# Attention on eight cores: order of the uses and scores, three banks for first scores, one bank for the sum over keys

### What is the reference?

```python
q = jax.nn.elu(q) + 1
k = jax.nn.elu(k) + 1
rot_q = apply_rope(q)
rot_k = apply_rope(k)
attn_num = jnp.einsum('bhid,bhjd->bhij', rot_q, rot_k)
attn_denom = jnp.einsum('bhid,bhjd->bhij', q, k)
attn_weights = attn_num / attn_denom
out = jnp.einsum('bhij,bhjd->bhid', attn_weights, v)
out = out.transpose(0, 2, 1, 3).reshape(B, N, D)
return out @ w_out + b_out
```

### What does the change do?

Four things change in the attention.

- TensorE's order in step k was use of the `r_m` pair of turn k-2, score into `ps_l` of turn k+1, use of the `r_l` pair of turn k-2, score of turn k+2. Now both uses come first and both scores after them.
- `ps_first` has three banks in place of two. The scores are still made two turns ahead, so a score waits for the restored reciprocal of three turns before it, not two.
- `ps_g` has one bank in place of two. The first use of round n waits for the rotation of round n-1, not n-2.
- VectorE rotates in turn 1 of a round, not 2, and copies `ps_second` right after the restored reciprocal, ahead of the rotation and of the other work of the turn.

```diff
 LAG = 2
-ROTATE_TURN, PROJECT_TURN = 2, 3
-
-M_BANKS = 2
+ROTATE_TURN, PROJECT_TURN = 1, 3
+
+M_BANKS, M_AHEAD = 3, 2
...
-        ps_g = ctx.enter_context(nc.psum_tensor("ps_g", [P, 2, BLK], F32))
+        ps_g = ctx.enter_context(nc.psum_tensor("ps_g", [P, BLK], F32))
...
-                    if n >= 2:
-
-                        pe.wait_ge(gq_ready, n - 1)
+                    if n >= 1:
+
+                        pe.wait_ge(gq_ready, n)
...
-            for k in range(-M_BANKS, len(TURNS) + LAG):
+            for k in range(-M_AHEAD, len(TURNS) + LAG):
 
                 if k >= LAG:
                     use_m(k - LAG)
+                    use_l(k - LAG)
                 if -1 <= k < len(TURNS) - 1:
                     l_score(k + 1)
-                if k >= LAG:
-                    use_l(k - LAG)
-                if k + M_BANKS < len(TURNS):
-                    m_score(k + M_BANKS)
+                if k + M_AHEAD < len(TURNS):
+                    m_score(k + M_AHEAD)
...
                 nc.vector.tensor_tensor(r_m[:, k % M_SLOTS, 1, :], product[:, k % L_SLOTS, :],
                                         ps_first[:, k % M_BANKS, :], ALU.mult).then_inc(second_inverted, 1)
+                if k + 2 < len(TURNS):
+                    copy_second(k + 2)
                 n, i = TURNS[k]
                 if i == ROTATE_TURN and n >= 1:
                     rotate(n - 1)
...
-                if k + 2 < len(TURNS):
-                    copy_second(k + 2)
```

More of the change, by code:

```diff
@@ L737, in use @@
                         pe.wait_ge(kv_ready, KV_PIECES * (n + 1))
-                    if n >= 2:
-                        pe.wait_ge(gq_ready, n - 1)
+                    if n >= 1:
+                        pe.wait_ge(gq_ready, n)
                 for a in range(2):
-                    last = nc.tensor.matmul(ps_g[a * KV:(a + 1) * KV, n % 2, :], kv[:, hp, a, j, :], r[:, a, :],
+                    last = nc.tensor.matmul(ps_g[a * KV:(a + 1) * KV, :], kv[:, hp, a, j, :], r[:, a, :],
                                             start=j == 0, stop=j == SEQ_TILES - 1)
@@ L863, in rotate @@
                     dve.wait_ge(projected, n - GQ_SLOTS + 1)
-                nc.vector.tensor_tensor(gq[:, n % GQ_SLOTS, :], ps_g[:, n % 2, :], rq_rep[:, n % 2, :],
+                nc.vector.tensor_tensor(gq[:, n % GQ_SLOTS, :], ps_g[:], rq_rep[:, n % 2, :],
                                         ALU.mult).then_inc(gq_ready, 1)
```

### Where does the old version spend its time?

One profiled execution on the slowest core, in us unless ns is written; L12 is line 12 of the kernel. 1 busy time (PEld: TensorE's weight loads), 2 busy tenths in 40 slices (PEclk: granted clock), 3 DMA queues, 4 the chain that ended last, 5 costly groups with the idle time before them and its releaser, 6 DMA issues. The chain is left out here.

```text
span 345.9 us, 4509 instructions; the slowest of 8 cores (337.5 to 345.9 us)
## 1 busy us (share of the span) xinstructions
PE 315.1 (91%) x1451; PEld 130.5 (38%) x1451; DVE 236.5 (68%) x536; ACT 242.6 (70%) x313; POOL 123.2 (36%) x119
## 2 busy tenths in 40 slices
PE   5896599998799999999899999999999799889995
PEld 2353112222132232231222332333353798654465
DVE  3695767763666676678877878796379477856733
ACT  2561789996699999998999998898378202611760
POOL 0151656656346556444344334334144102000000
PEclk9675589999899999999999999999999899989999
DMA  6566689672010000010000000010000000000001
GB/s 133 144 138 151 184 182 317 175 209 87 30 32 1 30 32 14 17 32 30 1 32 30 0 32 30 1 31 2 0 0 2 0 2 1 0 2 0 2 2 30
DMA packets 17786, 18.51 MB, mean 54 GB/s; under 512 B 2401, under 2 KB 14178, under 8 KB 17762
## 3 DMA queue, kind: packets, MB, share of 16 engines
q1 hardware_dynamic: 17762, 18.21, 19.5%
HBM read 13.23 MB, written 4.98 MB: 53 GB/s over the span
## 5 line engine op out<-in xcount | busy, mean ns | idle before, releaser
L683 POOL TENSOR_TENSOR r_m<-r_m,r_l 128x512 f32<-128x512 f32 x64 | 81.7, 1276 | 104.4 <-ACT r_l L823 104.4
L823 ACT ACTIVATE r_l<-r_l 128x1536 f32<-128x1536 f32 (+2 forms) x65 | 94.5, 1456 | 0.0
L846 DVE COPY r_m<-ps_second 128x512 f32<-128x512 f32 x64 | 44.3, 691 | 42.8 <-PE ps_second L710 38.5
L742 PE MATMUL ps_g<-r_m,kv 128*64 128x512 f32 x256 | 70.1, 626 | 0.0
L742 PE MATMUL ps_g<-r_l,kv 128*64 128x512 f32 x256 | 70.1, 626 | 0.0
L808 ACT ACTIVATE r_l<-ps_l 128x1024 f32<-128x1024 f32 x64 | 64.5, 1008 | 1.0 <-PE ps_l L710 1.0
L814 ACT ACTIVATE r_l<-r_l 128x512 f32<-128x512 f32 x64 | 40.3, 629 | 24.7 <-DVE r_l L854 24.6
L885 DVE TENSOR_TENSOR r_m<-r_l,ps_first 128x512 f32<-128x512 f32 x64 | 43.7, 683 | 6.1 <-ACT r_l L823 6.0
L854 DVE TENSOR_TENSOR r_l<-r_m,ps_first 128x512 f32<-128x512 f32 x64 | 44.0, 687 | 2.2
L710 PE MATMUL ps_first<-qk_st 64*128 64x512 bf16 x64 | 25.5, 398 | 12.9 <-DVE r_m L885 5.5
L710 PEld LDWEIGHTS ps_first<-qk_st 64*128 64x128 bf16 x64 | 5.9, 93 | 66.5 <-issue 65.2
(11 more groups left out here) (167 smaller groups left out, 321.8 us busy)
## 6 DMA issues: line engine op xcount, KB each, us to landing
rq_rep<-rq_scr SPq DMA_DIRECT2D x16, 256.0 KB, 3.3
qk_st<-qk_scr SPq DMA_DIRECT2D x3, 512.0 KB, 8.2
qk_scr<-parts SPq DMA_DIRECT2D x2, 672.0 KB, 4.8
qk_st<-qk_scr SPq DMA_DIRECT2D x1, 1024.0 KB, 7.6
qk_st<-qk_scr SPq DMA_DIRECT2D x6, 128.0 KB, 2.3
qk_st<-qk_scr SPq DMA_DIRECT2D x3, 256.0 KB, 4.3
qk_scr<-parts SPq DMA_DIRECT2D x2, 384.0 KB, 8.6
qk_scr<-parts SPq DMA_DIRECT2D x3, 224.0 KB, 5.7
```

The lines of the kernel that those rows point to most:

```text
L683: nc.gpsimd.tensor_tensor(r, r, product[:, k % L_SLOTS, :], ALU.mult).then_inc(first_inverted, 1)
L742: last = nc.tensor.matmul(ps_g[a * KV:(a + 1) * KV, n % 2, :], kv[:, hp, a, j, :], r[:, a, :], start=j == 0, stop=j == SEQ_TILES - 1)
L823: nc.scalar.activation(r, r, ACT.Exp, scale=-1.0).then_inc(inverted, 1)
L846: nc.vector.tensor_copy(r_m[:, k % M_SLOTS, 0, :], ps_second[:]).then_inc(second_copied, 1)
```

### What were the times without the change?

| what | value |
|---|---|
| time, median of 3 runs | 346.66 us (343.5 to 349.72) |
| profiled execution's own time | 347.71 us |
| its span, slowest core | 345.9 us (cores 337.5 to 345.9) |
| PE busy in the span | 315.1 us, 91% |
| ACT busy | 242.6 us, 70% |
| DVE busy | 236.5 us, 68% |
| POOL busy | 123.2 us, 36% |

### Faster or slower?

The kernel now needs 2.1% more time.

The changed kernel takes 353.87 us (median of 4 runs) where the kernel before takes 347.33: the ratio is 1.0209, with a 95% interval of 1.0145 to 1.0273. It is slower by about 2%.

A forecast was written before the change was run, and what follows sets the result against it. The prediction took TensorE to bound the attention. It summed 346.7 us, plus about 15 of stalls at the single bank, less 4 for the third first-score bank and earlier copy, to 357.5 us, range 350 to 363.

The forecast's parts named there:

- That TensorE bounds the attention, at 3.08 us a turn with a tile: Attention, 100 to 140 us: TensorE busy all 40 us, ScalarE 37.86; a turn takes 3.08 us with a tile, 2.66 without.
- That one bank adds a stall of score, copy and rotation: Round changes, single `ps_g` bank: a 2.2 us chain against TensorE's 0.62 to 1.46 us of work; stall about 1.5, 1.1 or 0.7.
- The stalls' total of 15 us: The 15 round changes: stalls of 0.7 to 1.5 us each, about 15 us in all, nearly all on TensorE's path.
- the three rounds without projection: Three round changes without projected tiles: stalls of 0.8 us each, as ScalarE's 2.84 against 2.66 us leaves 0.7 slack a round.
- The first stall: One of the 15 round changes, put at a stall of 1.5 us.
- the three with two tiles: Three round changes with two projected tiles for TensorE between the uses: stalls of 0.7 us each.
- Reordering removes no matmul: TensorE's new order of uses and scores: claimed to remove no matmul; no gain in time was given for it.
- The third bank of first scores and the earlier copy, together put at 4 us: Third `ps_first` bank gives back 3.3 us of reciprocal waits; earlier copy clears VectorE's other work before a score; both 4 us.
- 346.7 + 15 - 4: Whole kernel: 346.7 us, plus 15 of stalls, less 4 for the third bank and earlier copy, given as 357.5 us.
- a third of the 15 us: The part of the round-change stalls that stays if they mostly fall into slack, for a time of about 347 us.
- The way the prediction named to the other side: Stalls mostly fall into slack, as uncoupled ScalarE and VectorE let TensorE run light turns at 2.66 us after each; about 347 us.

### Why the prediction's range held, and which of its steps did not

The kernel became slower because the single PSUM bank of the r x kv sum makes TensorE wait at each of the 15 changes of round, until VectorE has copied a score and then rotated the old sum. These waits are 20.3 to 21.1 us on every core when no late load is added, and 28.2 us on the slowest core of the changed kernel, where one is. They eat up more than the new order of the uses and scores gives back. Four runs of altered kernels show it:

- With TensorE's old order put back in the changed kernel, so that only the banks, the rotation's turn and the copy's place differ from before, it took 360.4 us.
- With the rotation put ahead of the copy in the changed kernel, the regular waits for the rotation went and it took 346.4 us, the time of the kernel before.
- With the rotated queries of the third round loaded earlier as well, it took 337.7 us, 2.5% less than the kernel before.
- With two banks for the sum and two for the first scores, and all else as changed, no use waited for a rotation, and it still took 353.6 us: now the scores waited, 11.5 us for the restored reciprocal alone. So the bank cannot simply be given back.

From the first use to the last the attention took 195.7 us before, 205.5 changed and 190.3 with rotation first and early load (medians of the cores).

Step by step:

- **That TensorE bounds the attention, at 3.08 us a turn with a tile: right.** The kernel before has it busy for 40.00 of 40 us.
- **That one bank adds a stall of score, copy and rotation: right in mechanism, and in size where there is one projected tile.** It said about 1.1 us; the trace shows 1.12. Putting the rotation ahead of the copy removed it.
- **The stalls' total of 15 us: too small.** It was 20.3 to 21.1 us. The step that was mis-sized is the one for the three rounds without projection, put at 0.8 us each, 1.5 less ScalarE's slack. On core 0 of the changed kernel they measured 1.88, 2.77 and 1.49 us, 6.1 together and not 2.4. TensorE's turns without a tile had fallen to 2.41 us while ScalarE's three instructions kept to 2.82 us, and VectorE follows ScalarE. So TensorE came to the bank earlier, and VectorE did not. The first stall was 2.3 us and more on every core, not 1.5, and the three with two tiles came to 3.1, not 2.1.
- **That the new order leaves a turn's length alone ("Reordering removes no matmul" was all it said): wrong, the largest miss.** No matmul went, but a turn with a tile fell from 3.08 to 2.82 us, since a use after a use and a score after a score start sooner. With the new order taken out of the changed kernel it took 360.4 us, so the order gave back 6.5 us there.
- **The third bank of first scores and the earlier copy, together put at 4 us: right for the waits it named, wrong about the bank's role.** With the old order and three such banks the 3.3 us of waits for the restored reciprocal were gone on every core. But the bank is also what lets the new order pay. The order alone, with two such banks, took 348.0 us against 346.4 for the kernel before, with 11.7 us of waits for the restored reciprocal, because the loop from score to restored reciprocal (6.3 us) must then close in two turns. What the earlier copy gives by itself no run shows.
- **Not in the prediction: the load.** The third rotation waits for its rotated queries, 0.6 us on one core and 7.3 on another. With one bank this wait stops TensorE, and TensorE's next turn ran at half clock. Issuing that load earlier made the kernel take 349.6 us, 4.3 us less. It is not all new: on the slowest core of the kernel before the same load held VectorE for 4.6 us and TensorE for 3.5.
- **Not in the prediction: the clock after a stall.** After some of the regular stalls of 2.3 us and more TensorE's granted clock was low for about a turn. With the same stall of 2.78 us the round took 14.51 us on one core, where the clock fell, and 12.86 on another, where it did not.

Two sums in the prediction are slightly off: 346.7 + 15 - 4 is 357.7 us, not 357.5, and a third of the 15 us, with the 4 taken off, leaves 347.7 us, nearer 348 than 347.

The forecast of 357.5 us lay 3.6 us above the time because errors of both signs offset each other, not because each term held; that is luck. With stalls of 20.8 us and a kernel only 6.5 us slower, at least 14 us must have come back, and up to 18.6 if all 4.3 us of the load are counted as new, both worked out by difference, where the forecast had 4. As an estimate, 64 turns that are 0.26 us shorter give 16.6 us.

The way the prediction named to the other side was that the stalls fall mostly into slack. In rounds with a tile in every turn the stall did cost next to nothing (12.42 us for the round against 12.32), but not by slack: each turn had become 0.26 us shorter.

### What carries over to other kernels?

A second copy of a buffer is worth what the chain that frees it costs, less the time between the buffer's last and next use. When a bank is moved from one tile to another, write out both chains, and put the instruction that frees the scarcer bank ahead of those that feed a pipeline with room to spare. Before an order is called neutral, compare the start-to-start distance of like and unlike neighbours in the trace. And look for single long waits of the engine that frees the bank (here a load behind a row of weight loads). They can reach the engine that bounds the kernel even with two buffers, as they did on the slowest core of the kernel before, and with one buffer TensorE itself waits for them.

### What did the runs show of the hardware?

- In this kernel a matmul that follows one of its own form starts sooner. A pair of uses (fp32, 128x64 tiles) took 0.91 us to the next use's start and 0.96 or 1.02 us to a score's; a pair of scores (bf16, 64x128 tiles) took 0.22 us to the next score and 0.31 to anything else. The differences are 0.11 and 0.09 us; why the second of two uses takes 0.96 us to a score and a lone one 1.02 no run shows. The Trainium skill, "TensorEngine Tiling (Array Packing)", section "Key Properties", says that changing the tiling mode drains TensorE. The trace agrees in direction, with 0.09 to 0.11 us, but the type of the operands changes at the same borders and no run separates the two.
- TensorE that had been idle came back at half clock in some places and at full clock in others. After 8.5 us of idle time the granted clock was 0.50 between 85 and 90 us, and a use group's span was 1.98 us, not 1.08; after 2.77 us at 177 us it was 1.98 us as well. After 2.28 us it stayed at 1.08 on core 0, and after a like 2.39 us on core 1 it rose to 1.34 and then 1.98. So the length of one pause does not by itself tell what follows. The Trainium skill, "TensorE: Matmul & The Clock Gate", section "What's actually happening", names 1.2 and 2.4 GHz as the two states and activity as what releases the higher one; the granted 0.50 and 1.00 agree with the two states.
- The same program's spans differ by core by up to 9.3 us (341.9 and 351.2 us) in the changed kernel, and the two ends are the cores with the shortest and the longest wait for one load (0.6 and 7.3 us). The cores between do not all stand in the order of their waits.
